# Local attention: the inverse row sums are spread, transposed and multiplied into the weighted sum instead of into the probabilities

### What is the reference?

```python
def local_attention(q, k, v):                      # 8 heads of 64, window 64
    ...
    sim = jnp.einsum('bhwid,bhwjd->bhwij', bq, bk)
    sim = jnp.where(mask, -jnp.finfo(sim.dtype).max, sim)
    attn = jax.nn.softmax(sim, axis=-1)
    out = jnp.einsum('bhwij,bhwjd->bhwid', attn, bv)
    return out.reshape(b, h, n, d)

def _layer(x, ...):
    h = shift_token(x)
    q, k, v = jnp.split(h @ wqkv, 3, axis=-1)
    ...
    q, k = rotary_xpos(l2norm(q) * qs, l2norm(k) * ksc)
    x = x + local_attention(q, k, v)... @ wo
    h = layernorm(shift_token(x))
    a, g = jnp.split(h @ w1 + b1, 2, axis=-1)
    return x + (a * jax.nn.gelu(g, approximate=False)) @ w2 + b2
```

### Which lines change?

The probabilities stay undivided and are transposed right after the exponentials. VectorE writes the reciprocals of the sums of two steps spread over 512 columns (each of the 8 values per row repeated 64 times, so that a column stands for a feature), in one instruction per half. TensorE transposes this in four blocks to a free PSUM bank, ScalarE copies it to SBUF, and VectorE multiplies the weighted sum by it on its way out of PSUM, which replaces ScalarE's copy. The calls are reordered on TensorE, VectorE and ScalarE.

```diff
     def transpose_prob(pe, l, s, a):
-        pe.wait_ge(prob_ready, STEPS * unit(l, s) + a + 1)
+        pe.wait_ge(exp_ready, STEPS * unit(l, s) + a + 1)
...
+    def spread_totals(pe, l, s, half):
+        n = unit(l, s)
+        pe.wait_ge(inv_total_ready, 2 * n + half + 1)
+        pe.wait_ge(prob_T_ready, STEPS * n + 2 * half + 2)
+        for g in range(STEPS):
+            last = nc.tensor.transpose(total_bank(half)[:, g * P:(g + 1) * P], inv_total[:, half, g * P:(g + 1) * P], k.ident[:])
+        last.then_inc(totals_in_psum, 1)
...
-    def divide(dve, l, s, a):
-        i = STEPS * unit(l, s) + a
-        dve.wait_ge(exp_ready, i + 1)
-        nc.vector.reciprocal(inv_total[:, a, :], total[:, a, :]).then_inc(inv_total_ready, 1)
-        dve.wait_ge(inv_total_ready, i + 1)
-        nc.vector.tensor_tensor(by_row(prob[:, a]), by_row(prob[:, a]),
-                                inv_total[:, a, :].unsqueeze(2).broadcast_to([P, STEPS, P]),
-                                ALU.mult).then_inc(prob_ready, 1)
+    def invert_totals(dve, l, s, half):
+        dve.wait_ge(exp_ready, STEPS * unit(l, s) + 2 * half + 2)
+        nc.vector.reciprocal(inv_total[:, half].rearrange("p (g e d) -> p e g d", e=2, d=HEAD_DIM),
+                             total[:, 2 * half:2 * half + 2, :].unsqueeze(3).broadcast_to([P, 2, STEPS, HEAD_DIM]))\
+          .then_inc(inv_total_ready, 1)
+    def divide(dve, l, s, half):
+        dve.wait_ge(oT_in_psum, 2 * unit(l, s) + half + 1)
+        dve.wait_ge(totals_ready, 2 * unit(l, s) + half + 1)
+        after(dve, attn_in_psum, unit(l, s))
+        nc.vector.tensor_tensor(oT[:, HALF * half:HALF * (half + 1), :],
+                                o_bank(half).rearrange("p (c n) -> p c n", n=SEQ_LEN),
+                                inv_T[:, half].rearrange("p (c n) -> p c n", n=SEQ_LEN), ALU.mult).then_inc(oT_ready, 1)
...
-    def copy_oT(act, l, s, half):
-        act.wait_ge(oT_in_psum, 2 * unit(l, s) + half + 1)
-        after(act, attn_in_psum, unit(l, s))
-        nc.scalar.activation(oT[:, HALF * half:HALF * (half + 1), :],
-                             o_bank(half).rearrange("p (c n) -> p c n", n=SEQ_LEN), ACT.Copy).then_inc(oT_ready, 1)
+    def copy_totals(act, l, s, half):
+        act.wait_ge(totals_in_psum, 2 * unit(l, s) + half + 1)
+        nc.scalar.activation(inv_T[:, half], total_bank(half), ACT.Copy).then_inc(totals_ready, 1)
...
@@ TensorE
                         project_v(pe, l, 1, 0)
+                        transpose_prob(pe, l, 0, 3)
+                        spread_totals(pe, l, 0, 0)
                         weighted(pe, l, 0, 0)
                         project_v(pe, l, 1, 1)
-                        transpose_prob(pe, l, 0, 3)
                         transpose_qk(pe, l, 1, 0, KEYS)
+                        spread_totals(pe, l, 0, 1)
                         weighted(pe, l, 0, 1)
...
                         down(pe, l, 0, 2)
+                        spread_totals(pe, l, 1, 0)
                         weighted(pe, l, 1, 0)
+                        spread_totals(pe, l, 1, 1)
+                        if more:
+                            transpose_rows(pe, l + 1, 0)
+                        weighted(pe, l, 1, 1)
                         if not more and follow:
                             follow.pe(pe, 3)
-                        if more:
-                            transpose_rows(pe, l + 1, 0)
-                        weighted(pe, l, 1, 1)
...
@@ VectorE
                         rotate(dve, l, 1, 0, KEYS)
-                        divide(dve, l, 0, 0)
                         row_tops(dve, l, 0, 2)
-                        divide(dve, l, 0, 1)
                         row_tops(dve, l, 0, 3)
                         head_squares(dve, l, 1, 0, KEYS)
-                        divide(dve, l, 0, 2)
                         rotate(dve, l, 1, 0, QUERIES)
+                        invert_totals(dve, l, 0, 0)
                         unit_norm(dve, l, 1, 0, KEYS)
                         rotate(dve, l, 1, 1, KEYS)
+                        invert_totals(dve, l, 0, 1)
                         head_squares(dve, l, 1, 0, QUERIES)
                         head_squares(dve, l, 1, 1, QUERIES)
+                        divide(dve, l, 0, 0)
                         head_squares(dve, l, 1, 1, KEYS)
-                        divide(dve, l, 0, 3)
                         rotate(dve, l, 1, 1, QUERIES)
+                        divide(dve, l, 0, 1)
                         unit_norm(dve, l, 1, 0, QUERIES)
                         unit_norm(dve, l, 1, 1, KEYS)
+                        add_attention(dve, l, 0)
                         unit_norm(dve, l, 1, 1, QUERIES)
-                        add_attention(dve, l, 0)
...
                         row_tops(dve, l, 1, 2)
-                        divide(dve, l, 1, 0)
                         row_tops(dve, l, 1, 3)
                         ffn_affine(dve, l, 0)
-                        divide(dve, l, 1, 1)
-                        divide(dve, l, 1, 2)
-                        divide(dve, l, 1, 3)
+                        invert_totals(dve, l, 1, 0)
                         hidden(dve, l, 0, 0)
                         hidden(dve, l, 0, 1)
                         hidden(dve, l, 0, 2)
+                        invert_totals(dve, l, 1, 1)
+                        divide(dve, l, 1, 0)
                         add_ffn(dve, l, 0)
+                        divide(dve, l, 1, 1)
...
@@ ScalarE
                         square_qk(act, l, 1, 1, KEYS)
-                        copy_oT(act, l, 0, 0)
+                        copy_prob_T(act, l, 0, 3)
+                        copy_totals(act, l, 0, 0)
                         copy_v(act, l, 1, 1)
-                        copy_prob_T(act, l, 0, 3)
+                        copy_totals(act, l, 0, 1)
                         copy_qkT(act, l, 1, 0, KEYS)
-                        copy_oT(act, l, 0, 1)
...
                         copy_prob_T(act, l, 1, 2)
-                        copy_oT(act, l, 1, 0)
+                        copy_totals(act, l, 1, 0)
+                        copy_totals(act, l, 1, 1)
                         if more:
                             copy_hT(act, l + 1, 0)
                         if not more and follow:
                             follow.act(act, 4)
-                        copy_oT(act, l, 1, 1)
```

More of the change, by code:

```diff
@@ L1342, in local_attention @@
     exp_ready, inv_total_ready = sem("exp_ready"), sem("inv_total_ready")
-    prob_ready, prob_T_in_psum, prob_T_ready = sem("prob_ready"), sem("prob_T_in_psum"), sem("prob_T_ready")
+    prob_T_in_psum, prob_T_ready = sem("prob_T_in_psum"), sem("prob_T_ready")
+    totals_in_psum, totals_ready = sem("totals_in_psum"), sem("totals_ready")
     oT_in_psum, oT_ready, attn_in_psum = sem("oT_in_psum"), sem("oT_ready"), sem("attn_in_psum")
@@ L1360, in o_bank, with total_bank @@
     def o_bank(half): return psum[:, 4 + 2 * half, :]
+    def total_bank(half): return psum[:, 5 + 2 * half, :]
     ATTN = psum[:, 5, 0:SEQ_LEN]
@@ L1774, in run @@
     def run(follow):
-        nonlocal neg_top, total, inv_total, prob, prob_T, oT, f_stats, f_mv, f_var, f_rstd, fh, fhT, gelu, hid
+        nonlocal neg_top, total, inv_total, prob, prob_T, oT, inv_T, f_stats, f_mv, f_var, f_rstd, fh, fhT, gelu, hid
         with ExitStack() as work:
@@ L1783, in run @@
             total = sb("total", [P, STEPS, STEPS])
-            inv_total = sb("inv_total", [P, STEPS, STEPS])
+            inv_total = sb("inv_total", [P, 2, 512])
             prob = sb("prob", [P, STEPS, 512])
@@ L1787, in run @@
             oT = sb("oT", [P, HP, SEQ_LEN])
+            inv_T = sb("inv_T", [P, 2, 512])
             f_stats = sb("f_stats", [P, SEQS, T, 2 * 6])
@@ L1834, in _ @@
                         down(pe, l, 0, 2)
+                        spread_totals(pe, l, 1, 0)
                         weighted(pe, l, 1, 0)
-                        if not more and follow:
-                            follow.pe(pe, 3)
+                        spread_totals(pe, l, 1, 1)
                         if more:
@@ L1840, in _ @@
                         weighted(pe, l, 1, 1)
+                        if not more and follow:
+                            follow.pe(pe, 3)
                         if more:
@@ L2070, in _ @@
                             add_sin(pool, l + 1, 0, 1, QUERIES)
-    neg_top = total = inv_total = prob = prob_T = oT = f_stats = f_mv = f_var = f_rstd = fh = fhT = gelu = hid = None
+    neg_top = total = inv_total = prob = prob_T = oT = inv_T = f_stats = f_mv = f_var = f_rstd = fh = fhT = gelu = hid = None
     return Steps(run, begin_pe, begin_dve, begin_act, begin_pool)
```

### What did one profiled run look like?

One profiled execution on the slowest core, in us unless ns is written; L12 is line 12 of the kernel. 1 busy time (PEld: TensorE's weight loads), 2 busy tenths in 40 slices (PEclk: granted clock), 3 DMA queues, 4 the chain that ended last, 5 costly groups with the idle time before them and its releaser, 6 DMA issues. The chain is left out here.

```text
span 514.1 us, 7961 instructions; the slowest of 8 cores (503.6 to 514.1 us)
## 1 busy us (share of the span) xinstructions
PE 395.3 (77%) x2764; PEld 299.3 (58%) x2772; DVE 342.5 (67%) x837; ACT 252.5 (49%) x725; POOL 188.8 (37%) x164
## 2 busy tenths in 40 slices
PE   5889788879889688687867386857667888777795
PEld 5677677766565566545656254735345467454585
DVE  2456767646656675686644589799985965859633
ACT  1314444422246673484826546654533747358451
POOL 1013542310453615436001154366693640916301
PEclk9989999989985999999889678797989999999989
DMA  8920000000000000000000000000000000000000
GB/s 240 328 86 2 0 2 0 2 2 0 0 2 0 2 1 1 0 2 1 2 0 1 1 1 0 1 0 0 2 1 2 0 1 2 1 1 1 1 1 20
DMA packets 1047, 9.15 MB, mean 18 GB/s; under 512 B 112, under 2 KB 112, under 8 KB 752
## 3 DMA queue, kind: packets, MB, share of 16 engines
q1 hardware_dynamic: 1008, 8.65, 5.5%
HBM read 8.39 MB, written 0.26 MB: 17 GB/s over the span
## 5 line engine op out<-in xcount | busy, mean ns | idle before, releaser
L1676 POOL TENSOR_TENSOR loc_qk_sb<-loc_qk_sb,loc_by_sin_sb 128x512 f32<-128x512 f32 x32 | 44.7, 1397 | 72.7 <-DVE loc_by_sin_sb L1531 72.7
L186 PE MATMUL psum<-pack_first_sb 128*128 128x128 f32 x416 | 59.9, 303 | 9.4 <-DMA pack_first_sb<-pack_first 6.2
L186 PEld LDWEIGHTS psum<-pack_first_sb 128*128 128x128 f32 x416 | 57.9, 219 | 12.3 <-DMA pack_first_sb<-pack_first 6.2
L1186 POOL TENSOR_TENSOR ssm_read_sb<-ssm_state_sb,ssm_c_row_sb 128x512 f32<-128x512 f32 x32 | 42.4, 1326 | 54.6 <-ACT ssm_c_row_sb L1165 25.7
L1682 POOL TENSOR_TENSOR loc_inv_norm_sb<-loc_ss_sb,neg_half_sb 128x8 f32<-128x8 f32 x32 | 56.1, 1757 | 14.2 <-DVE loc_ss_sb L1540 13.7
L1651 ACT ACTIVATE loc_prob_sb<-psum,loc_neg_top_sb 128x128 f32<-128x128 f32 x128 | 45.2, 383 | 20.3 <-DVE loc_neg_top_sb L1559 20.1
L975 PE MATMUL psum<-ssm_read_sb,pack_first_sb 128*128 128x256 f32 x128 | 39.8, 443 | 4.7 <-DVE ssm_gated_sb L1057 2.5
L1549 DVE SCALAR_TENSOR_TENSOR loc_qk_sb<-loc_inv_norm_sb,loc_qk_sb 128x512 f32<-128x512 f32 x32 | 31.6, 998 | 12.7 <-POOL loc_inv_norm_sb L1682 11.4
L1389 PE MATMUL psum<-pack_loc_sb,loc_hT_sb 128*128 128x512 f32 x64 | 35.5, 667 | 3.5 <-ACT loc_hT_sb L1624 3.5
L1441 PEld LDWEIGHTS psum<-loc_kT_sb,loc_qT_sb 64*64 64x64 f32 (+1 forms) x512 | 25.8, 173 | 11.2 <-issue 7.6
L1441 PE MATMUL psum<-loc_kT_sb,loc_qT_sb 64*64 64x64 f32 (+2 forms) x512 | 31.7, 281 | 0.0
(11 more groups left out here) (206 smaller groups left out, 921.7 us busy)
## 6 DMA issues: line engine op xcount, KB each, us to landing
pack_loc_sb<-pack_loc SPq DMA_DIRECT2D x1, 4232.0 KB, 27.1
pack_lin_sb<-pack_lin SPq DMA_DIRECT2D x1, 1926.0 KB, 13.5
pack_moe_sb<-pack_moe SPq DMA_DIRECT2D x1, 768.0 KB, 7.1
pack_ssm_sb<-pack_ssm SPq DMA_DIRECT2D x1, 679.0 KB, 28.4
pack_first_sb<-pack_first SPq DMA_DIRECT2D x1, 332.0 KB, 5.0
x_sb<-x SPq DMA_DIRECT2D x1, 256.0 KB, 2.8
out<-x_sb SPq DMA_DIRECT2D x1, 256.0 KB, 2.0
```

The lines of the kernel that those rows point to most:

```text
L186: k.nc.tensor.matmul(out[:, 0:P], k.ident[:], k.ident[:], start=True, stop=True)
L1186: nc.gpsimd.tensor_tensor(read[:, s], state[:, s], c_row[:, s:s + 1, :].broadcast_to([P, C, W]), ALU.mult).then_inc(read_ready, 1)
L1676: nc.gpsimd.tensor_tensor(qk[:, j, half], qk[:, j, half], by_sin[:, j, half], ALU.add)\
```

### How fast was the old version?

| | |
|---|---|
| Time, median of 3 runs | 512.88 us (512.83 to 514.12) |
| The profiled execution: its own time, and the span of its slowest core | 515.89 us, 514.1 us |
| TensorE busy | 395.3 us, 77% of the span |
| VectorE busy | 342.5 us, 67% |
| ScalarE busy | 252.5 us, 49% |
| GpSimd busy | 188.8 us, 37% |
| Mean granted TensorE clock of the slowest core (of the others: 0.937 to 0.964) | 0.932 |

### What happened to the run time?

New time over old: 1.094, so slower.

The changed kernel takes 1.094 times as long as the kernel before (95% interval 1.089 to 1.099): about 561 us against 512.9, so 48 us more. The median of all its runs is 565.75 us (560.64 to 573.76); in some executions the cores of one die had a lower TensorE clock throughout, and the ratios here leave those out. The profiled execution has a span of 558.8 us on its slowest core, with a mean granted clock of 0.908 (before: 0.932). VectorE is busy for 376.0 us instead of 342.5, TensorE for 416.3 instead of 395.3, ScalarE for the same 253 us.

The account below looks back on a forecast made before the run. The prediction took a chain between VectorE, GpSimd and TensorE in the local attention as the bound. Four pairs at 4 + 3 us made 28 us, about 1 us absorbed, giving 540 us, range 518 to 558.

Parts of the forecast that it names:

- The price of a long reciprocal: On VectorE in the local attention: a reciprocal over 512 elements takes 3.3 us, estimated at 6.5 ns per element.
- The work added to VectorE: In the local attention, VectorE gains 8.0 us and loses 3.4, so 4.5 us more per sequence.
- The second sequences: Second sequence's softmax: feed-forward sum waits behind reciprocal and multiply, ending at 196.6 to 197.2 instead of 194.1, 3 us each.
- The first sequences: First sequence's softmax: the new VectorE operations stand among the second sequence's rotations and norms, costing 4 us each.
- ScalarE is even: ScalarE in the local attention: two copies added for two removed, so no change.
- The other side: Long reciprocal costs only 0.69 us, VectorE saves 0.7 us per sequence, kernel takes about 508 us; chance of faster 0.12.

### Why the direction was right and the size too small

The kernel became slower, as forecast, but by 48 us and not by 27. **The main cause is that the change lengthened the chain through VectorE, above all by 16 reciprocals over 512 elements at 3.34 us each: added alone to the kernel before, they took it to 1.070 times its time, about 36 us more. Beside that, the change left TensorE one long wait behind which its clock fell, and put one norm behind a late addition.** Taken one at a time out of the changed kernel (1.094 times the time before), three parts give back like amounts: the long reciprocals 1.8 points (hundredths of the time before), the clock 2.1 and the place of the norm 2.5, each known to about a point. No single one carries the loss.

- **The price of a long reciprocal: right.** It was estimated from a slope of 6.5 ns per element between reciprocals of 2 and 4 elements, 3.3 us for 512. The trace has 3.34 us. With only 13 ns between the two known durations, so close a hit was partly luck. The work added to VectorE was right with it: 4.5 us per sequence forecast, and its busy time rose by 33.5 us, 4.2 for each of eight. In the kernel before, with nothing added but these 16 reciprocals, the time rose to 1.070 (about 36 us). Taking them out of the changed kernel (a small reciprocal and a spreading copy, 0.62 us together) gave 1.076; out of the changed kernel with TensorE's clock held up by spare matmuls, 1.044 instead of 1.073, about 3 points. That they cost 7 points where they are added and 3 where they are removed I put down to the divides that are still there in the first case; no run shows that by itself. In the first case TensorE also waited 7.6 us in one piece for the last divide, and its clock fell.
- **The second sequences, 3 us each: right where the clock held.** These are the stretches in which the second sequence of a pair is in its softmax; in the first ones, below, it is the first sequence. In the second ones the feed-forward sum was forecast to end 2.5 to 3.1 us later behind the reciprocal, the spread, the weighted sum and the multiply. It ends 2.8 us later (4.9 us after its matmuls begin instead of 2.1), and at a granted clock of 1.00 the whole sequence takes 38.9 us instead of 36.6. With the stretches behind them these sequences lost 12.8 us in all against 12 forecast; that this fits so well is luck, since 2.9 us of it are a low clock in one of them.
- **The first sequences: the term that was mis-sized, 4 us forecast and 8.1 measured.** The prediction set the 3.4 us of the removed divides off against the new work in full, and took the rest as the loss. In one of these sequences, 9.0 us longer, the norms of the second sequence's keys come 5.4 us later; 2.5 us more come from TensorE's clock and 1.1 from the place of the last norm (the two points below). With the reciprocals added to the old kernel, which keeps its divides, the norms come 6.1 us later. So taking 3.4 us of divides off VectorE brought about 1 us there: in their place VectorE waited 0.84 us for scores and 1.20 us for ScalarE's squares.
- **TensorE's clock: left out.** Before, a divide stood close ahead of the norms, and what it released kept TensorE busy nearly up to them; the longest wait in that part of the sequence was 1.3 us. Without it TensorE has done all its other work 4.7 us before the norms and waits for them in one piece (4.2 us with the reciprocal made short). Behind that wait the granted clock is 0.50, the lower level of 1.2 GHz: the next transposes take 1.97 us instead of 1.09 and the output matmuls 2.67 to 3.62 instead of 1.95, 1.6 to 2.5 us on the path of a first sequence, and one second sequence runs at a mean of 0.84 and needs 41.8 us instead of 38.9. With 14 spare matmul calls (28 matmuls, 3.4 us at full clock) in that wait the changed kernel went from 1.094 to 1.073, and the one with the short reciprocal from 1.076 to 1.044. The Trainium skill ("TensorE: Matmul & The Clock Gate", section "HAM oscillation — how this bites in real kernels") says that waits between bursts of matmuls bring the clock down and that each later burst then starts slow; the trace agrees, with up to 3.62 us against 1.95 for the same 16 matmuls.
- **The order of one norm: left out of the sum.** The change puts the last norm of the second sequence behind the addition that waits for the output matmuls. Put back alone, the kernel took 1.069; with the short reciprocal as well, 1.043 instead of 1.076. In the first sequences this is worth only about 1 us each; of the other 6 us in the trace 2.8 came from a second sequence that no longer ran at the low clock, so part of it is the same money as the point above.
- **ScalarE is even: right.** It is busy 252.8 us after and 252.5 before.
- **The other side, a reciprocal as cheap as a multiply and a faster kernel:** the reciprocal made short, at 0.62 us with its copy, left the kernel at 1.076, and at 1.044 with the clock held. The change was slower even so: the second sequences' chain alone is 1.6 us longer each (38.2 against 36.6 us at a clock of 1.00), and a first one takes 28.0 us instead of 25.6.

What stays open: the three parts overlap, so their shares of 2 to 3 points each don't add up exactly. With all three taken out at once, and more spare work than the wait could hold, the kernel took 527.8 us at its best, against 514.3 for the kernel before on the same chip at its best. So 2 to 3 points may be left, without an interval; the second sequences' longer chain, four times 1.6 us, is about half of that, and the rest has no cause shown.

### What carries over to other kernels?

Invert the few values first and spread them afterwards: a reciprocal over 8 columns and a copy to 512 took 0.62 us, one reciprocal over 512 took 3.34. When an operation is taken off an engine, look at where it stood: 3.4 us of divides that stood ahead of other waits were worth about 1 us. And when work is moved so that TensorE runs out of work well before what it waits for, check how long a wait that leaves in one piece, because the matmuls behind it may run at the lower clock. Some spare matmuls sized to the wait show whether that costs time: here 3.4 us of them in waits of 4.2 and 4.7 us gave back 3 and 2 points.

### What did the runs show of the hardware?

A reciprocal on VectorE costs 6.5 ns per element and partition (3.34 us for 128x512), 7.8 times a copy of the same shape (0.43 us). The Trainium skill ("VectorE: DVE Perf Modes", section "First, the fixed hardware budget") says that it is an iterative division with a repeat count of 8. It gives no duration, and no run here ties the measured ratio to that count. TensorE's granted clock fell to 0.50 in the wait of 4.7 us, and 0.7 us behind one of 4.2; at the same place in the old kernel, with waits of 1.0 to 1.2 us, the matmuls kept their full speed. It could be low in the next sequence too, for about the first 13 us of it: 42.0 us at a mean of 0.84 against 38.2 at 1.00 for the same work.
